# Where the key strips are transposed in the causal stage of a four-stage float32 network

**Profile.** The page is one execution under the profiler, slowest core; times in us unless marked ns, Lnnn a source line. Parts: engine busy times, 40 slices in busy tenths (PEclk is TensorE's granted clock), DMA queues, the critical chain, the costliest instruction groups (busy, mean ns, idle before and its releaser), DMA issues.

```text
span 1236.2 us, 19068 instructions
## 1 busy us (share of the span) xinstructions
PE 997.8 (81%) x6640; PEld 615.3 (50%) x6640; DVE 728.7 (59%) x1882; ACT 546.5 (44%) x1234; POOL 447.9 (36%) x457
## 2 busy tenths in 40 slices
PE   6998698879875777899479986988798757778994
PEld 3666376547642444444336663765476424444443
DVE  4676598579765654330346765985797656543303
ACT  3740465466532554541046404654665325545410
POOL 2244486168450322200122444861684503212001
PEclk9886799999895698799888867999998956987997
DMA  8000110011000000000100001100110000000001
GB/s 350 1 1 0 26 25 15 1 31 27 6 1 1 1 2 1 1 1 1 34 3 2 1 0 27 23 15 1 31 27 6 1 0 1 2 1 1 1 1 34
DMA packets 11631, 21.62 MB, mean 17 GB/s; under 512 B 1424, under 2 KB 6928, under 8 KB 11024
## 3 DMA queue, kind: packets, MB, share of 16 engines
q1 hardware_dynamic: 11248, 18.60, 5.1%
q10 hardware_dynamic: 288, 1.79, 0.4%
HBM read 11.87 MB, written 1.05 MB: 10 GB/s over the span
## 4 chain that ended last, share of the span: by engine, by line
PE 60%; DVE 22%; issue 6%; ACT 5%; POOL 5%; DMA 1%; POOLq 1%; SPq 0%; DVEq 0%; ACTq 0%
PE bank L362 10%; PE bank L759 9%; PE bank L411 5%; PE bank L396 5%; PE bank L456 4%; PE bank L680 4%; DVE arena L1134 3%; PE bank L523 2%; PE bank L647 2%; PE bank L749 2%; DVE arena L1035 2%; DVE arena L1036 2%; PE bank L666 2%; PE bank L578 2%; PE bank L634 2%
## 5 line engine op out<-in xcount | busy, mean ns | idle before, releaser
L362 PE MATMUL bank<-consts_sb,arena 128*128 128x128 f32 x960 | 155.1, 311 | 73.2 <-DVE arena L1126 26.1
L1247 ACT ACTIVATE arena<-bank 128x512 f32<-128x512 f32 (+2 forms) x284 | 136.9, 550 | 169.6 <-PE bank L362 137.8
L362 PEld LDWEIGHTS bank<-consts_sb,arena 128*128 128x128 f32 x960 | 125.1, 160 | 134.3 <-issue 76.2
L1134 DVE TENSOR_REDUCE arena<-bank 128x2 f32<-128x1024 f32 (+3 forms) x128 | 98.1, 819 | 105.2 <-PE bank L634 105.2
L1518 POOL TENSOR_TENSOR rstd<-vareps,neghalf 128x1 f32<-128x1 f32 x96 | 54.2, 565 | 265.9 <-DVE vareps L819 265.1
L1611 POOL TENSOR_SCALAR_AFFINE_SELECT arena<-arena 128x256 f32<-128x256 f32 x128 | 51.5, 416 | 219.7 <-ACT arena L1429 217.4
L1555 POOL TENSOR_TENSOR arena<-arena,neghalf 128x16 f32<-128x16 f32 x32 | 93.0, 2906 | 91.2 <-DVE arena L995 91.2
L456 PE MATMUL bank<-weights,x_features 128*128 128x512 f32 x192 | 102.9, 656 | 20.6 <-DVE arena L1008 8.6
L759 PE MATMUL bank<-arena,weights 128*128 128x512 f32 x256 | 111.9, 594 | 1.6 <-ACT arena L1485 1.6
L1356 ACT ACTIVATE arena<-bank,arena 128x128 f32<-128x128 f32 x256 | 70.6, 371 | 86.9 <-DVE arena L1036 86.9
L1429 ACT ACTIVATE arena<-bank 128x1024 f32<-128x1024 f32 (+1 forms) x96 | 81.8, 882 | 45.8 <-PE bank L666 45.3
(11 more groups left out here) (165 smaller groups left out, 1840.1 us busy)
## 6 DMA issues: line engine op xcount, KB each, us to landing
arena<-arena SPq DMA_DIRECT2D x56, 130.0 KB, 2.3
weights<-wts_dram SPq DMA_DIRECT2D x1, 2824.0 KB, 19.4
weights<-wts_dram SPq DMA_DIRECT2D x1, 1817.0 KB, 13.5
weights<-wts_dram SPq DMA_DIRECT2D x1, 1561.0 KB, 9.6
x_tokens<-x_dram SPq DMA_DIRECT2D x6, 256.0 KB, 3.0
consts_sb<-consts_dram ACTq DMA_DIRECT2D x1, 1232.5 KB, 7.0
out_dram<-x_inner SPq DMA_DIRECT2D x16, 64.0 KB, 1.5
consts_sb<-consts_dram SPq DMA_DIRECT2D x1, 768.0 KB, 4.7
```

Source lines behind the costliest of these rows:

```text
L362: mm = pe.transpose(bank[:, i * P:(i + 1) * P], src, ident)
L1134: ins = dve.tensor_reduce(mx3[:, u % 2, t, 2 * p:2 * p + 2], scores[:, :, at:at + (t + 1) * P], AX, ALU.max)
L1247: return act.activation(dst, src, ACT.Copy)
```

**Old kernel.**

| what | value |
|---|---|
| median of 3 runs | 1235.23 us (1230.69 to 1264.14) |
| the profiled execution's own time | 1237.87 us |
| its span in the trace | 1236.2 us |
| TensorE matmul busy | 997.8 us (81%) |
| VectorE busy | 728.7 us (59%) |
| ScalarE busy | 546.5 us (44%) |
| GpSimd busy | 447.9 us (36%) |
| on the chain that ended last | TensorE 60%, VectorE 22%, issue 6%, ScalarE 5% |

**Reference program.**

```python
def _L1_attn_ref(x, Wk, Wq, Wv, Wo, bo, kln_g, kln_b, qln_g, qln_b):
    B, T, E = x.shape
    k = jnp.einsum('bte,fe->btf', x, Wk).reshape(B, T, HEADS, HEADSIZE)
    q = jnp.einsum('bte,fe->btf', x, Wq).reshape(B, T, HEADS, HEADSIZE)
    v = jnp.einsum('bte,fe->btf', x, Wv).reshape(B, T, HEADS, HEADSIZE)
    k = _layernorm(k, kln_g, kln_b)
    q = _layernorm(q, qln_g, qln_b)
    scale = E ** (-0.25)
    q = q * scale
    k = k * scale
    dot = jnp.einsum('bihd,bjhd->bhij', q, k)
    causal = jnp.triu(jnp.ones((T, T), dtype=bool), k=1)
    dot = jnp.where(causal, -jnp.inf, dot)
    att = jax.nn.softmax(dot, axis=-1)
    out = jnp.einsum('bhij,bjhd->bihd', att, v).reshape(B, T, E)
    return jnp.einsum('bte,fe->btf', out, Wo) + bo
...
x = _layernorm(x + _L0_attn_ref(x, ...), axis=-1)
x = _layernorm(x + _L0_ffn_ref(x, ...), axis=-1)
x = _layernorm(x + _L1_attn_ref(x, ...), axis=-1)
x = _layernorm(x + _L1_ffn_ref(x, ...), axis=-1)
```

**Modification.** The strips of unit u + 1's keys are transposed, and copied to SBUF, in step 3u instead of step 3u + 2, the number of steps to a unit (`NG`) being 3. The place within a step stays: on TensorE behind `second_pass`, `values`, `q_strips` and `head_outputs`, on ScalarE behind the exponentials and `q_strips`. As keys of a batch now come ahead of its queries, `k_strips` gets the wait for the batch's strips that `q_strips` has.

```diff
         Q2_AT = {NG * (u + 1): u for u in range(G)}
         Q_AT = {NG * u + 1: u + 1 for u in range(G - 1)}
-        K_AT = {NG * u + 2: u + 1 for u in range(G - 1)}
+        K_AT = {NG * u: u + 1 for u in range(G - 1)}
         V_AT = {NG * u + LAG + 1 + i: (u, i) for u in range(G) for i in range(NG)}
         OUT_AT = {NG * u + LAG + NG: u for u in range(G)}
         HEADS_AT = {NG * u + LAG + NG + 1: u for u in range(G)}
...
                 def k_strips(u):
+                    pe.wait_ge(strips_ready, NT * (u // 4 + 1))
                     bank = take(pe, ("kS", u), [(kS_ready, u + 1)], bank=6)
                     transposes(bank, strip_sources(KS, u)).then_inc(pe_kS, 1)
```

**Predicted.** The prediction took the kernel to be bound, where the change acts, by a chain of waits alternating between TensorE and VectorE. Gains of 5.8 and 0.8 us make 6.6 us a pass, 13 us for two: 1235 to 1222 us, range 1208 to 1236.

**After the run.** New time over old: 0.9871, so faster.

The changed kernel took 1218.55 us, the median of 4 runs (1214.73 to 1219.71), against 1235.28 us for the kernel before: a ratio of 0.9871, 95% interval [0.9832, 0.9911].

What follows compares the result with a forecast made beforehand.

Steps and rivals of the forecast that it cites:

- The saving at the boundary: At each steady unit boundary, with the keys already there, the next unit's scores start 2.05 us earlier, behind the output transposes.
- The price of the moved transposes: At the end of step 3u, the four key transposes still cost 0.60 us on the chain, though VectorE idles there.
- The steady units: In the causal stage, 1.45 us saved for each of about four steady units per pass: 5.8 us.
- The other boundaries: The three non-steady boundaries of a pass, with moved transposes in steps 0, 3 and 18, together gain 0.8 us.
- the third boundary: The boundary whose moved keys fall in step 18, where the gather waits for one more copy, about 0.7 us.
- The prices: In steps 0 and 3, transposes queuing in bank 6 behind projections and shifted strips, plus the copy ahead: 2 us a step.
- The sum: Over the whole kernel, 6.6 us gained a pass, 13 us for two: 1235 becomes 1222 us, 1.1% less.
- The rival: TensorE's clock falls more often: two more slow units per pass cost 17.6 us, giving 1240 us; held less likely, without own chance.

**Why the prediction was right.**

The main cause of the gain is the one forecast: with the keys moved, TensorE no longer stands at each unit boundary waiting for bank 6 and for the keys' copy, and a steady unit takes 11.50 us instead of 13.16 us at the same full clock.

**The saving at the boundary.** It was forecast that the next unit's scores would start 2.05 us sooner, since VectorE's read of bank 6, the key transposes and their copy leave the chain. Measured: the last step of a steady unit fell from 5.88 to 3.62 us, 2.26 us. Most of the difference is the scores themselves: they take 0.44 us right behind other matmuls, and 0.62 us behind a wait, which the forecast left out. The parts were told apart. With the output transposes, and VectorE's read of them, one step later and the keys left in their place, a steady unit took 12.41 us: the wait for that read is 0.75 us. The key transposes, 0.59 us, only change their place, and the rest is the 0.73 us copy and the shorter scores. With the keys left in the last step, but ahead of the values instead of behind the output transposes, a unit fell to 11.67 us, nearly as low as the 11.50 us of the change. So the cause is the place in bank 6's queue, and in a steady unit the first step has no merit of its own beyond a queue that is short there. (That kernel as a whole took 1227.05 us; in its profile the causal stages were 16.4 us shorter, but 4.8 us were lost in the rest of the kernel, for a reason that is not shown.)

**The price of the moved transposes.** It was forecast that they cost 0.60 us on the chain, though VectorE is idle at that point. Measured: the first step grew by 0.59 us. Transposing the keys twice added another 0.43 us a unit. Slowing their copy by 0.44 us added nothing to a steady unit.

**The steady units.** Forecast at 1.45 us for each of four in a pass, 5.8 us. Measured at the full clock: 13.16 to 11.50 us, 1.66 us each in three of them. The fourth, the third unit of a pass, begins at the low clock (0.50); where its clock was alike in both kernels, in the second pass, it gained 0.99 us (14.93 to 13.94 us), as its first step grew by 1.41 us at that clock. Together this makes about 6.0 us.

**The other boundaries.** Forecast at 0.8 us for three: the terms written down give 0.54 us for steps 0 and 3, and the third boundary's share was not worked out. In the first pass, where the first two units of both kernels ran at 0.50, they gained 0.87 and 0.11 us, 1.0 us together. The seventh gained 0.24 us in one pass and lost 0.09 us in the other, with clocks that differ. The prices were of the size forecast, 2 us, in step 0 (2.10 us) and step 3 (1.87 us). In step 18 the price was twice as high (1.42 us against 0.7 us): the gather stands behind both the transposes (0.60 us) and their copy, and the forecast named only the copy. That the prices in steps 0 and 3 come largely from bank 6 was shown by giving four projections a bank of their own: at like clocks these two steps got 1.49 and 1.47 us shorter. That kernel took 1204.11 us against 1214.88 us for the change beside it, a part of which is a higher clock in steps 1 and 6.

**The sum.** The broken chain through bank 6 is worth about 7.0 us a pass where the clocks are alike, 13.9 us of the 17.9 us that the causal stages became shorter. The forecast had 6.6 us a pass and 13 us; 1218.55 us was measured where 1222 us was forecast.

**The clock.** The rival was that the tighter order would let the clock fall more often and end at 1240 us, and the forecast held it likelier that the clock would stay about as it was. It moved, and on balance the other way; the forecast had no term for it. The remaining 4.0 us of the causal stages lie where the clock readings differ. The sixth unit, 14.57 us with a fall to 1.2 GHz before, took 11.49 us, and 1.4 us of that is clock, in each pass. The second pass gained another 3.4 us in its first two units, where the clock was at 0.80 to 1.00 in three steps instead of 0.50. The third and seventh units gave 0.7 us. About 3.0 us were lost again behind the seventh units: the last stretch of the second pass took 17.04 us at 0.73 instead of 15.20 us at 0.86. The rival's price was too high as well: it took the seventh unit (17.50 us at 0.78) for a slow steady unit, but that one also holds the gather and other extra work. With filler matmuls in the waits of the old order it took 15.29 us at a clock of 1.00, so only about 2.2 us of the 4.4 us is clock. The same fillers, with no order changed, brought the whole to 1227.86 us, a ratio of 0.9918, and the sixth unit from 14.57 to 13.22 us, its first step at 1.00 instead of 0.67. So at least there the old order's waits cost it clock. How much of the change's gain in any one run is clock can't be fixed to the microsecond, since the clock falls and rises at other places from profile to profile.

The Trainium skill's page "Perfetto Trace Analysis", section "Optimization Strategy", says that one and the same gap, repeating on the engine that should be saturated, can mean too little SBUF or PSUM for the next tile. The trace agrees: at each steady boundary TensorE stood 0.68 us waiting for VectorE to free the shared bank 6, 4.3 us in six waits of its transposes in the second pass's causal stage, and 0.9 us in two were left when the bank's users were spread.

**What to carry to other kernels.**

When several small jobs share one buffer, follow the buffer through a step and look for two of them in a row with another engine's read between them: both the wait and the second job's own latency then lie on the chain. Move the job that is needed last-minute to where the buffer is free early, and price the move by the time it takes on the engine that everybody waits for, however idle the others look there. Before choosing the place, list who else uses the buffer in the first and last rounds, as their schedule differs from the steady one.

**What the runs showed of the hardware.**

The old order of the causal stage has two steady speeds. In a run of the kernel with only the projections moved (1276.07 us), TensorE's granted clock stayed at 0.50 (1.2 GHz) over four units in a row, 18.8 us each, with matmuls on record for 17.04 us of each; in the kernel before, the steady units, which have the same order, ran at 1.00 (2.4 GHz) in 13.16 us. None of the six profiles with the keys in the first step showed its steady units at the low level, which does not show that they can't fall to it.

Short waits may cost more than their length. With the keys in the middle step TensorE waited 0.77 us for a copy in each unit, and in most units the clock then fell to 0.50 for 3.4 us, which made the unit 13.8 us instead of 12.31 us. One steady unit of six had the same wait and no fall, so that the wait is the cause is not shown. The Trainium skill's page "TensorE: Matmul & The Clock Gate", section "A second HAM failure mode: psum-queue depth-cycling", describes a bf16 kernel whose clock swings between its two levels as small idle times between groups of matmuls recur; this float32 kernel's clock swung too, with a longest wait of TensorE of 0.8 us in these steady units.

Five filler matmuls in the waits at five unit boundaries of a pass made the old order faster (ratio 0.9918). But 52 of them ahead of the stage, which lifted the granted clock from 0.59 to 0.96 up to the first maxima, left the steps behind no shorter.
